# Attention and quantised feed-forward on one core: another order at the opening, at the change of phase and at the end

### What is the reference?

```python
# x: (32, 128, 512), ctx: (32, 128, 128), Wc: (512, 512)
# gate_w, val_w: (2048, 512), out_w: (512, 2048)
q = layernorm(x)                                   # 16 heads of 32, in 4 groups
scores = einsum('bghsd,bgtd->bghst', qh, kh) / sqrt(32)
out = einsum('bghst,bgtd->bghsd', softmax(scores), vh)
x = x + out @ Wc.T + bc

def bit_linear(x, w, b):
    gamma_x = clip(max(abs(x), axis=-1), 1e-05, None)
    x_dq = clip(round(x * 127 / gamma_x), -128, 127) * gamma_x / 127
    gamma_w = clip(mean(abs(w)), 1e-05, None)
    w_dq = clip(round(w / gamma_w), -1, 1) * gamma_w
    return x_dq @ w_dq.T + b

z = layernorm(x)
gate = silu(bit_linear(z, gate_w, gate_b))
val = bit_linear(z, val_w, val_b)
return x + bit_linear(gate * val, out_w, out_b)
```

### What does the change do?

- Opening: the unread products are other in number and place (between the first turns of k and q, 5 calls and 16 small products become 8 calls; after the second turn of q 15 calls become 7; the last 6 go), and the turns and splits of the projection weight `wc` stand in another order on TensorE, ScalarE and VectorE.
- The first tile's layer norm is applied by VectorE; GpSimd only takes the power for it. GpSimd splits tile 0 before it takes the low part of its maxima.
- In attention step 30 the projection is parted in two, half of it before the turned scores. The last tile's projection stands behind the first part of `up` of tile 1, and VectorE's residual of that tile moves with it.
- The turns of `w_up` and `w_down` have a semaphore each, and tile 2's `turn_x` stands ahead of the wait for the last projection.
- The last tile's first half is rounded, and its rounding constant taken off, by VectorE instead of ScalarE and GpSimd.

The names of the new semaphores are left out below.

```diff
--- before.py
+++ after.py
...
@@ -261,7 +262,7 @@
                 sp.wait_ge(tern_ready, chunk + 1)
                 up = w_up[:, :, :, :].rearrange("p m k n -> p (m k) n")
                 sp.dma_start_transpose(up[:, :, chunk * P:(chunk + 1) * P],
-                                       tern[:, 0:2, :].rearrange("p m n -> p (m n)")).then_inc(w_turned, 16)
+                                       tern[:, 0:2, :].rearrange("p m n -> p (m n)")).then_inc(w_up_turned, 16)
                 sp.dma_start_transpose(w_down[:, chunk, :].rearrange("p (r n) -> p r n", n=P), tern[:, 2, :]).then_inc(w_turned, 16)
 
             def second_pass(t):
@@ -323,10 +324,9 @@
             sp.wait_ge(shifted, TILES - 2)
             straight(0, 1, turn_x)
             straight(31, 32, second_pass)
-            straight(1, 2, turn_x)
+            straight(1, 3, turn_x)
             sp.wait_ge(wc_done, TILES)
             sp.dma_start(bo[:], b_out.unsqueeze(0).to_broadcast([P, D])).then_inc(bo_in, 16)
-            straight(2, 3, turn_x)
             straight(0, 34, step2)
             for s in stored:
                 sp.wait_ge(s, 16 * TILES // 2)
@@ -424,7 +424,7 @@
                     pool.tensor_tensor(h[t.half][:, part, :], gate[:, part, :], val[:, part, :], ALU.mult).then_inc(h_ready, 1)
 
             def unround(t):
-                if t.there():
+                if t.there() and t.n < TILES - 1:
                     wait(pool, h_placed[0], t.n * 16)
                     pool.wait_ge(hr_ready, t.n * 2 + 1)
                     half_h = h[t.half][:, 0:2, :].rearrange("p c n -> p (c n)")
@@ -445,9 +445,11 @@
                 ln2(t.ahead(4))
                 add_bo(t.ahead(1))
 
-            straight(0, 3, ln)
+            pool.wait_ge(var_ready, 1)
+            pool.tensor_tensor(rstd[:, 0:1], var_eps[:, 0:1], minus_half[:], ALU.pow).then_inc(rstd_ready, 1)
+            straight(1, 3, ln)
+            straight(0, 1, split)
             straight(0, 1, low_m)
-            straight(0, 1, split)
             straight(1, 2, low_m)
             straight(3, 4, ln)
             straight(1, 2, split)
@@ -516,7 +518,8 @@
             def signs(t):
                 chunk = t.n - WCHUNKS
                 act.wait_ge(w_rounded, chunk * 3 + 3)
-                wait(act, w_turned, chunk * 32)
+                wait(act, w_up_turned, chunk * 16)
+                wait(act, w_turned, chunk * 16)
                 act.activation(tern[:], w_in[:, t.half, :, :], ACT.Sign, bias=-ROUND).then_inc(tern_ready, 1)
 
             def attend(t):
@@ -557,14 +560,14 @@
                     straight(1, 2, place_q)
                 act.activation(wc_perm[:, r, :].rearrange("p (h g d) -> p h g d", h=PER_GROUP, g=GROUPS),
                                wc_in[:, r, :].rearrange("p (g h d) -> p h g d", g=GROUPS, h=PER_GROUP), ACT.Copy).then_inc(wc_permuted, 1)
+            high_wc(0)
             straight(2, 3, place_k)
             straight(2, 3, place_q)
-            high_wc(0)
+            low_wc(0)
             high_wc(1)
-            low_wc(0)
-            low_wc(1)
             straight(0, 1, exps)
             high_wc(3)
+            low_wc(1)
             low_wc(3)
             for part in range(3):
                 sum_abs(Tile(0, 0), part)
@@ -595,13 +598,14 @@
             def unround(t):
                 if t.there():
                     wait(act, h_placed[1], t.n * 16)
-                    act.wait_ge(hr_ready, t.n * 2 + 2)
+                    act.wait_ge(hr_ready, t.n * 2 + (2 if t.n < TILES - 1 else 1))
                     half_h = h[t.half][:, 2:4, :].rearrange("p c n -> p (c n)")
                     act.activation(hq[:, 1024:2048], half_h, ACT.Copy, bias=-ROUND).then_inc(hq_ready[1], 1)
 
             def step2(t):
                 silu(t.ahead(1), 0)
-                round_h(t, 0)
+                if t.n < TILES - 1:
+                    round_h(t, 0)
                 round_h(t, 1)
                 unround(t)
                 silu(t.ahead(1), 1)
@@ -718,17 +722,18 @@
                         last = pe.matmul(DEN[rows(g), :], ones[:, 0:HD], PT[:, g, :], start=True, stop=True)
                     last.then_inc(den_done, 1)
 
-            def project(t):
+            def project(t, first=0, last_hd=PER_GROUP):
                 if t.there():
                     pe.wait_ge(ol_ready, t.n + 1)
                     wait(pe, x_done, t.n)
                     pe.wait_ge(k_placed, min(t.n + 5, TILES))
-                    for hd in range(PER_GROUP):
+                    for hd in range(first, last_hd):
                         part = slice(hd * P, (hd + 1) * P)
                         pe.matmul(Y[:], oH[:, t.half, part], wcH[:, hd, :], start=(hd == 0), stop=False)
                         pe.matmul(Y[:], oH[:, t.half, part], wcL[:, hd, :], start=False, stop=False)
                         last = pe.matmul(Y[:], oL[:, t.half, part], wcH[:, hd, :], start=False, stop=(hd == PER_GROUP - 1))
-                    last.then_inc(wc_done, 1)
+                    if last_hd == PER_GROUP:
+                        last.then_inc(wc_done, 1)
 
             def spread_totals(t):
 
@@ -751,7 +756,8 @@
                 turn_m(t.ahead(1))
 
             def turn_wc(hd):
-                pe.wait_ge(wc_permuted, KD)
+                if hd == 0:
+                    pe.wait_ge(wc_permuted, KD)
                 if hd == 1:
                     pe.wait_ge(k_placed, 3)
                 if hd == 2:
@@ -781,35 +787,30 @@
             keep_awake(O, 5)
             pe.wait_ge(ident_made, 2)
             straight(0, 1, turn_k)
-            keep_awake(O, 5)
-            for _ in range(4):
-                for g in range(GROUPS):
-                    pe.matmul(SS[:, g, 0:P], ones_r[rows(g), :], ones_r[rows(g), :], start=True, stop=True)
+            keep_awake(O, 8)
             straight(0, 1, turn_q)
             pe.wait_ge(k_placed, 1)
             straight(1, 2, turn_k)
             keep_awake(O, 2)
             straight(0, 1, scores)
             straight(1, 2, turn_q)
-            keep_awake(DEN, 15)
+            keep_awake(DEN, 7)
             pe.wait_ge(maxed, 1)
             straight(1, 2, scores)
-            straight(0, 1, turn_m)
+            turn_wc(0)
             pe.wait_ge(k_placed, 2)
             straight(2, 3, turn_k)
             straight(2, 3, turn_q)
-            turn_wc(0)
+            straight(0, 1, turn_m)
+            less_high_wc(0)
             turn_wc(1)
-            less_high_wc(0)
-            less_high_wc(1)
+            turn_wc(2)
             straight(0, 1, turned_scores)
             straight(0, 1, less_maxima)
             straight(1, 2, turn_m)
-            turn_wc(2)
+            less_high_wc(1)
+            less_high_wc(2)
             turn_wc(3)
-            less_high_wc(2)
-            pe.wait_ge(wc_placed[0], 2)
-            keep_awake(Y, 6)
 
             def first_step(t):
                 scores(t.ahead(1))
@@ -824,7 +825,20 @@
             straight(1, 2, first_step)
             straight(2, 16, step)
             straight(16, 17, lambda t: step(t, spread_totals))
-            straight(17, 32, step)
+            straight(17, 30, step)
+
+            def parted_step(t):
+
+                scores(t.ahead(1))
+                values(t.ahead(-1))
+                project(t.ahead(-2), 0, 2)
+                turned_scores(t)
+                less_maxima(t)
+                project(t.ahead(-2), 2, PER_GROUP)
+                turn_m(t.ahead(1))
+
+            straight(30, 31, parted_step)
+            straight(31, 32, step)
 
             def up(t, u):
 
@@ -861,19 +875,23 @@
 
             straight(31, 32, values)
             straight(30, 31, project)
-            pe.wait_ge(w_turned, 32 * WCHUNKS // 2)
+            pe.wait_ge(w_up_turned, 16 * WCHUNKS // 2)
             straight(0, 1, lambda t: up(t, 0))
             pe.wait_ge(exp_done, TILES)
             straight(0, 1, lambda t: up(t, 1))
-            straight(31, 32, project)
-            pe.wait_ge(w_turned, 32 * WCHUNKS)
+            pe.wait_ge(w_up_turned, 16 * WCHUNKS)
             pe.wait_ge(m_placed, TILES)
             pe.wait_ge(den_turned, TILES)
             straight(0, 1, lambda t: up(t, 2))
             straight(0, 1, lambda t: up(t, 3))
+            straight(1, 2, lambda t: up(t, 0))
+            straight(31, 32, project)
+            for u in range(1, 4):
+                straight(1, 2, lambda t: up(t, u))
+            pe.wait_ge(w_turned, 16 * WCHUNKS)
             pe.wait_ge(x_done, TILES)
             pe.wait_ge(o_scaled, TILES)
-            straight(0, 33, step2)
+            straight(1, 33, step2)
 
 
         @block.vector
@@ -887,6 +905,25 @@
                     dve.bn_aggr(mean_var[:, t.half, :], stats[:, t.half, :]).then_inc(ln_step, 1)
                     dve.wait_ge(ln_step, t.n * 2 + 2)
                     dve.tensor_scalar(var_eps[:, t.half:t.half + 1], mean_var[:, t.half, 1:2], LN_EPS, None, ALU.add).then_inc(var_ready, 1)
+
+            def first_ln():
+
```

(49 more changed lines are left out.)

### What did one profiled run look like?

How to read it: one execution, slowest core, us unless ns; L and a number is a source line. 1 busy time by engine, 2 the same in 40 slices (tenths; PEclk the granted TensorE clock), 3 DMA queues, 4 the chain that set the end, 5 groups by cost and what they waited for, 6 DMA issues and landing times.

```text
span 609.4 us, 12270 instructions
## 1 busy us (share of the span) xinstructions
PE 598.1 (98%) x4264; PEld 321.2 (53%) x4264; DVE 527.5 (87%) x872; ACT 428.8 (70%) x589; POOL 484.5 (80%) x554
## 2 busy tenths in 40 slices
PE   8899999999999999999999999999999999999997
PEld 8566666666666666564444444444444444444443
DVE  4788888888888888768999999999999999999981
ACT  3766666667888888886777776867667867676732
POOL 5588888888888888857898888888878887878670
PEclk9999999999999999999999999999999999999999
DMA  8355545453999997642352534434334443634244
GB/s 287 97 176 157 150 161 153 136 157 113 216 225 249 222 235 192 145 91 45 69 105 64 119 70 112 87 78 90 93 73 110 88 96 79 104 73 110 63 101 120
DMA packets 157164, 77.87 MB, mean 128 GB/s; under 512 B 114352, under 2 KB 138928, under 8 KB 157104
## 3 DMA queue, kind: packets, MB, share of 16 engines
q1 hardware_dynamic: 156816, 76.97, 53.5%
q10 hardware_dynamic: 288, 0.13, 0.1%
HBM read 41.42 MB, written 8.39 MB: 82 GB/s over the span
## 4 chain that ended last, share of the span: by engine, by line
PE 89%; DVE 6%; issue 2%; ACT 1%; POOL 1%; DMA 1%; SPq 0%; POOLq 0%; DVEq 0%
PE SS L840 21%; PE TD L840 11%; PE Y L851 8%; PE O L851 8%; PE Y L728 6%; PE SS L676 6%; PE O L710 5%; PE Y L730 5%; PE SS L687 5%; PE Y L729 5%; PE TD L718 4%; PE TD L665 2%; DVE peak_c L1042 1%; DVE PT L1035 1%; DVE w_in L1035 1%
## 5 line engine op out<-in xcount | busy, mean ns | idle before, releaser
L424 POOL TENSOR_TENSOR h<-PT,w_in 128x1024 f32<-128x1024 f32 x64 | 151.3, 2365 | 14.2 <-ACT PT L587 10.2
L840 PE MATMUL SS<-w_up,xqT 128*128 128x512 bf16 x688 | 157.2, 379 | 0.8 <-DVE PT L1035 0.8
L587 ACT ACTIVATE PT<-PT 128x1024 f32<-128x1024 f32 x64 | 67.7, 1057 | 71.1 <-DVE PT L1035 71.1
L840 PEld LDWEIGHTS SS<-w_up,xqT 128*128 128x128 bf16 x688 | 67.1, 98 | 82.5 <-DVE PT L1035 1.7
L593 ACT ACTIVATE h<-h,quant_h 128x1024 f32<-128x1024 f32 x64 | 70.0, 1142 | 20.6 <-DVE quant_h L1058 20.6
L840 PE MATMUL TD<-w_up,xqT 128*128 128x512 bf16 x336 | 79.4, 379 | 0.9 <-DVE w_in L1035 0.7
L1042 DVE TENSOR_REDUCE peak_c<-h 128x1 f32<-128x1024 f32 x64 | 77.6, 1213 | 2.3 <-POOL h L424 2.1
L896 DVE TENSOR_REDUCE m<-SS 128x16 f32<-128x2048 f32 x32 | 73.3, 2290 | 7.1 <-PE SS L676 5.2
L491 ACT ACTIVATE PT<-SS 128x2048 f32<-128x2048 f32 x32 | 60.2, 1882 | 17.9 <-PE SS L693 17.9
L431 POOL TENSOR_SCALAR w_in<-h 128x1024 bf16<-128x1024 f32 x32 | 33.4, 1043 | 46.0 <-ACT h L593 46.0
L1035 DVE SCALAR_TENSOR_TENSOR PT<-SS,step_x,b_up 128x1024 f32<-128x1024 f32 x43 | 54.9, 1278 | 6.0 <-PE SS L840 5.9
(11 more groups left out here) (135 smaller groups left out, 1223.3 us busy)
## 6 DMA issues: line engine op xcount, KB each, us to landing
X<-in_x SPq DMA_DIRECT2D x32, 256.0 KB, 4.2
w_in<-in_L_ffn_gate_w SPq DMA_DIRECT2D x32, 256.0 KB, 2.9
w_in<-in_L_ffn_val_w SPq DMA_DIRECT2D x32, 256.0 KB, 3.4
w_in<-in_L_ffn_out_w SPq DMA_DIRECT2D x32, 256.0 KB, 3.9
out<-y_out SPq DMA_DIRECT2D x32, 256.0 KB, 2.3
v_in<-in_ctx SPq DMA_DIRECT2D x32, 64.0 KB, 3.8
k_side<-in_ctx SPq DMA_DIRECT2D x30, 64.0 KB, 4.4
X<-in_L_xattn_Wc SPq DMA_DIRECT2D x1, 1024.0 KB, 7.5
```

Of the source, the lines that this page charges most:

```text
L424: pool.tensor_tensor(h[t.half][:, part, :], gate[:, part, :], val[:, part, :], ALU.mult).then_inc(h_ready, 1)
L587: act.activation(part, part, ACT.Silu).then_inc(silu_done, 1)
L840: last = pe.matmul(pairs[n % 3][:, c, :], xqT[:, t.half, k * P:(k + 1) * P], w_up[:, part, k, columns], start=(k == 0), stop=(k == KD - 1))
```

### How fast was the old version?

| | |
|---|---|
| median of 3 runs | 612.99 us (612.86 to 616.01) |
| the profiled execution | 611.2 us, span 609.4 us |
| TensorE (PE) busy | 598.1 us, 98% of the span |
| VectorE (DVE) busy | 527.5 us, 87% |
| GpSimd (POOL) busy | 484.5 us, 80% |
| ScalarE (ACT) busy | 428.8 us, 70% |
| chain of waits that ended last | PE 89%, DVE 6%, issue 2%, ACT, POOL and DMA 1% each |

### What did the forecast say?

TensorE was taken to bound the kernel, busy 98% of the span. Terms 2.1 + 0.6 + 1.2 + 0.6 = 4.5 us of 612.99 gave 608.5 us, range 606.6 to 611.2.

### What happened to the run time?

The kernel now needs 0.7% less time.

The changed kernel takes 608.14 us (median of 13 runs, 606.88 to 609.91) against 612.88 us for the kernel before (13 runs, 611.17 to 616.01). The ratio is 0.993, with a 95% interval of 0.9918 to 0.9941: 4.74 us less, 0.77%. Single executions of either kernel differ by some 2 us with TensorE's granted clock, which has a mean of 0.999 to 1.000 in some and of 0.996 or 0.997 in others (1.000 is the upper level, 2.4 GHz, throughout); the profiled execution of the kernel before is one of the first kind, that of the changed kernel (609.34 us) one of the second.

A forecast was written before the change was run, and what follows sets the result against it.

The forecast's parts named there:

- 2.1 from the opening: Opening: fewer unread records start the second scores earlier and no longer hold the third scores; about 2.1 us together.
- 1.8 from the end of the attention phase: End of attention: parting a projection fills a gap, 0.6 us, and projecting tile 31 later closes idle time, 1.2 us.
- 0.6 from the tail: Tail: rounding both halves at once brings the last tile's transposes and store forward by 0.3 to 1 us, taken as 0.6.
- the earlier second scores: Opening: scores freed about 1.6 us earlier, but second maxima wait for m's first turn and start perhaps 0.6 us earlier.
- the first layer norm on VectorE: Opening: counted inside the 2.1 us and mostly covered by the longer unread run before it; no size of its own.
- a gap of 0.59 us: End of attention, at 253.28 us: parting a projection around the maxima should fill this TensorE gap, 0.6 us.
- later idle time: End of attention: VectorE gets first biases about 3 us sooner; idle at 285.64 and two smaller stretches close, about 1.2 us.
- The way to end slower that was named: Opening: fewer fillers drop TensorE's clock, some 6 us of products double, about 614.5 us; slower by over 0.5%: 0.05.

### Why was the prediction right, and where it was not?

The forecast was 608.5 us as 2.1 from the opening, 1.8 from the end of the attention phase and 0.6 from the tail; measured were 608.14 us. Direction, size and range held. One term did not.

The main cause is the cut of unread products in the opening. With only two of their runs cut (15 calls to 7, the last 6 gone) and all else as before, the kernel took 610.30 us against 613.08, 2.78 less. With all of the opening's edits and nothing else it took 608.42 us against 613.06; in executions at a mean granted clock of 0.999 or more 608.32 against 611.47, 3.15 of the 4.11 us that the whole change brings there. The size was right where it was argued: from the first to the fourth scores, the stretch in which the cut products stood, 21.20 us became 19.08, 2.12 less against the 2.1 forecast.

That little of the earlier second scores would survive was right as well. The new order puts the first turn of m, the tile's maxima, behind other turns, and the second maxima start at 14.79 us; with the old order and the two cuts they start at 13.92, and the third scores at 19.84 instead of 20.41. So the new order earns nothing that shows there: with it first to fourth scores take 0.66 us more than with the two cuts alone (19.08 against 18.42). Nor does the first layer norm on VectorE: it is done at 6.28 us, but TensorE is still at its unread run until 7.47, and the first scores start 0.24 us later than before.

The step that failed is the one on the end of attention, that parting a projection would fill a gap of 0.59 us before the turned scores (0.6 us) and that later idle time would close (1.2 us). The 0.59 us gap closed, and of the later idle time 0.20 us was left; yet with these edits alone the kernel took 613.13 us against 613.06, 0.20 us less at the same clock. The half projection takes about 1.6 us (252.37 to 253.96) and stands before the turned scores, so these start 4.55 us after the last scores instead of 3.61 and the exponentials behind them later; from there to the exponentials of the last step ScalarE has no idle time, and the last values wait for it. Gaps of 0.39, 0.23 and 0.63 us came in TensorE's timeline. With that step undivided and all else as changed, the way from the last scores to the first product of the third matrix took 42.86 us instead of 43.51, and 43.71 in the kernel before: parting cost 0.65 us where 0.6 was to be won, and the rest of the edits earned 0.85 of the 1.2. The idle time was read as a place to put work into, without asking whose chain ran through what would be pushed back.

The tail was undersized: 0.6 forecast, 0.88 in the profile and 1.02 by the times at the same clock with the tail's edits alone (610.45 against 611.47). The mechanism was the one named: VectorE rounds one half while ScalarE rounds the other, the two transposes start earlier and with them the store behind them that frees an output buffer. The roundings took 0.75 and 0.69 us on VectorE, where ScalarE's and GpSimd's had stood one behind the other.

The way to end slower that was named, TensorE falling to its lower clock, does happen: 0.50 from 28 to 31 us after a gap of 1.82 us. The forecast read the danger from the first unread products of the kernel before, 10 records in 2.06 us (a line that its rows do not show) against 30 in 3.51 later:

```profile
3.82 2.06 PE L778 MATMUL O<-ones_r 128*128 128x128 f32 x10
```

Between 12 and 24 us, where it was feared, the clock stayed at 1.00 in the profile. The fall costs the changed kernel about 2.3 us (609.68 against 607.36). But the kernel before has the same gap and executions at the lower mean too: 14 of 23 were at 0.996 or 0.997, of the changed kernel's 6 of 13. So the fall did not set the cut's gain against a loss. It moves the medians: at the same clock the change brings 4.11 us, and the rest of the 4.74 comes from the shares of executions, those that fell and, in the kernel before, those that take 612.7 to 613.1 us at the full clock (four of nine; none of the changed kernel's seven, 606.88 to 608.14, lies that far above the others). These numbers are too few to put either share down to the change.

Of the 4.11 us the compared stretches of the profiles give 2.12, 0.20 and 1.43, less 0.24 at the start: 3.5 us. Of the other 0.6, 0.3 is that the profiled execution of the kernel before took 611.17 us and not 611.47; the rest is within the spread of the changed kernel's executions. That the sum came out so near is in part luck: 1.6 us that the end of attention did not bring were made up by a larger tail, by 0.50 us from a stall on VectorE that went away (told below) and by the shares of executions.

### What carries over to other kernels?

Unread products cost time wherever real work is ready: here 3.28 us fewer of them brought 2.78 us. Cut those first, and try some where the engine truly waits, which here went with a mean clock of 0.999 or more in five executions of five. Before filling one engine's gap, look at which engine has no gap behind it: here half a projection put ahead of its input moved the last exponentials by 0.95 us, and 0.65 of that stayed. And compare executions at the same granted clock before a difference of half a per cent is put down to a term.

### What had not been expected of the hardware

The same gap, TensorE's 1.8 us of idle time before the fourth scores, is followed by a granted clock of 0.50 in one execution and of 1.00 in another. Of the profiled executions it fell in the changed kernel, in the changed kernel with the projection of step 30 undivided, and in the kernel before with two runs of unread products cut; it did not fall in the kernel before, nor in that kernel with the opening's edits alone, with those between the phases alone or with the tail's alone. The Trainium skill, on the page "TensorE: Matmul & The Clock Gate", Part 1, says that the gate goes by how busy the engine was of late, and that its watch does not start with the kernel, so that runs of one kernel differ; the runs agree, with a mean clock of 0.997 in six executions of the changed kernel and of 1.000 in seven.

A VectorE instruction on 128x2 elements that takes 0.22 us in the steps beside it took 2.27 in the kernel before, and 8 us later TensorE waited 0.46 us for VectorE. The line and, of the queues in the stretch from 442.5 to 444 us, the only packet:

```profile
443.08 2.27 DVE L1023 TENSOR_SCALAR step_x<-gamma,peak_x 128x2 f32<-128x2 f32 x1
```

```profile
q14 instruction: 1, 0.01, 1.4%
```

The stall is in the profiles of all four kernels here that have the old opening on VectorE (the kernel before, and that kernel with the edits between the phases, with the tail's edits or with fewer unread products) and in none of the four with the new layer norm. So it seems to go with the program and not with the execution, at one profile of each. With the opening's edits alone the way from the third matrix's first product to the end takes 0.50 us less than in the kernel before. The Trainium skill, on the page "Runtime: NRT & Kernel Launch", section "Instruction fetch mechanics", says that each engine's instruction memory is refilled in blocks by the engine's own DMA queue; the instruction packet beside the stall would fit that, but the changed kernel has a packet of that queue in the same stretch and no stall there, so the cause stays open.

The start differs as well. In the profile of the kernel before with the edits between the phases alone the first context tile landed later, and TensorE stood idle for 0.56 us among its first unread products:

```profile
4.21 0.45 PE L658 MATMUL Y<-ident,k_side 128*128 128x128 f32 x1 [0.56 <-DMA k_side<-in_ctx]
...
7.77 1.11 PE L666 MATMUL TD<-ident,xn 128*128 128x128 f32 x4
```

The turn that takes 0.66 us in the kernel before took 1.11 here, and the first scores started at 9.88 us instead of 8.45: an opening that was not edited cost 1.4 us more. The late tile alone does not explain it, for with the opening's edits alone TensorE stood idle longer at the same place and the turn took 0.60 us:

```profile
4.32 0.45 PE L659 MATMUL Y<-ident,k_side 128*128 128x128 f32 x1 [0.67 <-DMA k_side<-in_ctx]
```

The execution with the slow start took 612.95 us at a mean clock of 1.000; of the five of that kernel at this clock it and one other (612.76) stand above three at 611.25 to 611.27. The kernel before has such a group as well, seven of its 14 executions at that clock; that a slow start makes it there too is likely but not shown, since its profiled execution is of the lower group.
